# 64-wide self-attention: probability transposes as 64-row tiles into two banks, and the weight fold moved behind the first projections

## The edit

Three things change. The 128x128 transposes of a head pair become sixteen transposes of 64 rows by 128 columns: query rows 0 to 63 go into one bank, rows 64 to 127 into the other, and the two row halves alternate. ScalarE evicts the first bank, VectorE the second, each for both heads, into the places in probsT that the values step expects; so both evictions can start only after the sixteenth transpose. The fold moves in each engine's program from the front to behind the first block's projections, and the DMA of the output bias goes behind that of layer 0's weights, with a semaphore of its own. ORDER and BANKS are new throughout, since the steps are others.

```diff
-                    def turned(r, h2):
-                        yield
-                        T = claim((b.act, b.dve)[h2], k, "pT", r, h2)
-                        pe.wait_ge(*b.dve.at(k, "norm", r, h2))
-                        for kt in range(NT):
-                            for ti in range(NT):
+                    def turned(r):
+                        into = [None] * 2
+                        for h2 in range(2):
+                            yield
+                            if h2 == 0:
+                                into = [claim((b.act, b.dve)[u], k, "pT", r, u) for u in range(2)]
+                            pe.wait_ge(*b.dve.at(k, "norm", r, h2))
+                            for a in range(4):
+                                kt, ti = a // 2, a % 2
                                 c = (h2 * 2 + ti) * N + kt * P
-                                last = tr(T[:, kt * N + ti * P:kt * N + (ti + 1) * P], b.p[:, r % 2, c:c + P])
-                        last.then_inc(*b.pe.mark(k, "T", r, h2))
+                                for u in range(2):
+                                    rows, at = slice(64 * u, 64 * u + 64), (4 * h2 + a) * 64
+                                    last = nc.tensor.transpose(into[u][:, at:at + 64], b.p[rows, r % 2, c:c + P],
+                                                               ident[rows, rows])
+                                    if h2 and a == 3:
+                                        last.then_inc(*b.pe.mark(k, "T", r, u))
...
-                    yield from turned(7, 0)
+                    yield from turned(7)
                     yield from project_out(range(0, 6))
-                    yield from turned(7, 1)
                     yield from values(7)
...
+        def half_turned(b, u):
+            return b.pT[:, :, :].rearrange("p r n -> p (r n)").rearrange("p (a u c) -> p a u c", u=2, c=64)[:, :, u, :]
...
-                        act(b.pT[:, 0, :], bank(s, k, "pT", r, 0)[:, :], ACT.Copy).then_inc(*b.act.mark(k, "pT", r, 0))
+                        act(half_turned(b, 0), bank(s, k, "pT", r, 0)[:, :].rearrange("p (a c) -> p a c", c=64), ACT.Copy).then_inc(*b.act.mark(k, "pT", r, 0))
...
-                        v.tensor_copy(b.pT[:, 1, :], bank(s, k, "pT", r, 1)[:, :]).then_inc(*b.dve.mark(k, "pT", r, 1))
+                        v.tensor_copy(half_turned(b, 1), bank(s, k, "pT", r, 1)[:, :].rearrange("p (a c) -> p a c", c=64)).then_inc(*b.dve.mark(k, "pT", r, 1))
...
-            for part in range(3):
-                yield
-                left, right, _ = fold_job(s, part)
+            def fold_weights():
+                for part in range(3):
+                    yield
+                    left, right, _ = fold_job(s, part)
...
+                    if k == 0:
+                        yield from fold_weights()
...
-                sp.dma_start(out_bias[:, :, :].rearrange("p k d -> p (k d)"),
-                             t["out_bias"].partition_broadcast(P)).then_inc(consts_loaded, 16)
...
                 sp.dma_start(weights[0][:, :], t["weights0"]).then_inc(weights_loaded[0], 16)
+                sp.dma_start(out_bias[:, :, :].rearrange("p k d -> p (k d)"),
+                             t["out_bias"].partition_broadcast(P)).then_inc(bias_loaded, 16)
```

More of the change, by code:

```diff
@@ L75 @@
 ORDER = dict(
[L76 to L133, removed]
+    tensor=("0010100001111110000000000111110001111100000011001011110100110110111001101000110111000110100001100000"
+            "1000101011111011100101000001111111110000100011101001100101001110101100100101101101000001010111110110"
+            "0101010001101011001011101000100010001011111000011111111100011110100101100011110000111101011100111100"
+            "0001111110110101101000101010010000100000110011111111100000000101101100010111110010100110110011001001"
+            "0010111101010000100110101011100101001101000000011000011111001000001111010011000000110010111101001101"
+            "1011100110100011011100011010000110000010001010111110111001010000011111111100001000111010011001010011"
+            "1010110010010110110100000101011111011001010100011010110010111010000001100010110111000111111111000111"
+            "1010010110001111000011110101110011110000011111101101011010001010100100001000001100111111111000000001"
+            "0110110001011111001010011011001100100100101111010100001001101010111001010011010000001010000111111000"
+            "0000111110001100000011001011110100110110111001101000110111000110100001100000100010101111101110010100"
+            "0001111111110000010011100101100101001110101100100101101101000001010111110110010101000110101100101110"
+            "1000000101001011111000011111111100011110100101100011110000111101011100111100000111111011010110100010"
+            "1010010010000000110011111111100000000101101100010111110010100110110011001001001011110101000010011010"
+            "1011100101001101000000100001011111000001001111100010100000110010111101001101101110011010001101110001"
+            "1010000110000010001010111110111001010000011111111100001000111010011001010011101011001001011011010000"
+            "0101011111011001010100011010110010111010000001110000111110000111111111000111101001011000111100001111"
+            "0101110011110000011111101101011010001010100100001000001100111111111000000001011011000101111100101001"
+            "1011001100100100101111010100001001101010111001010011010000"),
@@ new lines @@
+    scalar=("0010011000001001000111100011111000001101001111000111101011100011110000111100001011010110000001001111"
+            "0111110000010111101100000000111100000000011110111110111010101111000001110110100001111101000001101111"
+            "1110001111000011101000111100001111011110001110100110101000101010000011110100100011111000001100111111"
+            "1111100001111110000100000010001010001111100100010111100000001100100000011011110001010000110100111100"
+            "0111101011100011110000111100001011010110000001001111011111000001111100110000000011110000000001111011"
+            "1110111010101111000001110110100001111101000001101111111000111100001110100011110000111101111000111010"
+            "0101101000101010000011110100100011111000001100111111111110000111111000010000001000101000111110010001"
+            "0111100000001001100000110011110001100000110100111100011110101110001111000011110000101101011000000100"
+            "1111011111000001110110110000000011110000000001111011111011101010111100000111011010000111110100000110"
+            "1111111000111100001110100011110000111101111000111010011010100010101000001111010010001111100000110011"
+            "1111111101000111111000010000001000101000111110010001011110000000100110010100001111000110000011010011"
+            "1100011110101110001111000011110000101101011000000100111101111100000111110011000000001111000000000111"
+            "1011111011101010111100000111011010000111110100000110111111100011110000111010001111000011110111100011"
+            "1010011010100010101000001111010100001111100000110011111111111001010111100001000000100010100011111001"
+            "00010111100000"),
@@ new lines @@
+    vector=("0010110001000000110000111011100011001010110110010111111100001101100111000011001101100000100000011010"
+            "1011100111110111100001011111000000000111101101110000000000100010101111111110001011110111110000000101"
+            "0111101000011111110000001111110000001110101010100000000000101010110111111101111101110101110110010110"
+            "1000110101101010101101101101101010000001111110111110001000110000000011111101011001000001111010000011"
+            "1110010011011110111111111010000001111000010000000000111111101100000101111000000011111100000011000010"
+            "1100010011001000011000110010110110100101111111000011001101110000110011011000001000000110101011100111"
+            "1011111000010111110000000001111011011100000000001000101011111111100010111101111100000001010111101000"
+            "0111111100000011111100000011101010101000000000001010101011111110111111011101011101100101101000110101"
+            "1010101011011011011010010000011111101111100001001100000000111111010110010000011110100000111110010011"
+            "0111101111111110100000011110000100000000001111111011000001011110000000111111000000110000101100010001"
+            "1001000110001100101101011001011111110000110011011100001100110110000010000001101010111001111011111000"
+            "0101111100000000011110110111000000000010001010111111111000101111011111000000010101111010000111111100"
+            "0000111111000000111010101000100000000101001011011111110111110111010111011001011010001101011010101011"
+            "0110110110101000001011111011111100000011000000001111110101100100000111101000001111100010110111101111"
+            "1111101000000111100001000000000011111110110000010111100000001111110000001010001011001000110010000110"
+            "0101001011010110100111110110001100110111000011001101100001000000011010101110011110111110000101111100"
```

(121 more changed lines are left out.)

10 lines of the change are left out of this document (removed).

## The computation

```python
# layers 0 and 2, self-attention (layer 2 rotates q and k first)
q = (h @ Wq).reshape(b, n, 16, 64)          # n = 256 tokens
k = (h @ Wk).reshape(b, n, 16, 64)
v = (h @ Wv).reshape(b, n, 16, 64)
sim = einsum('bihd,bjhd->bhij', q, k) * 64 ** -0.5
out = einsum('bhij,bjhd->bihd', softmax(sim), v).reshape(b, n, 1024)
x = out @ Wo + bo + x
# cross-attention of layers 0 and 2: out @ Wo with v = ctx @ Wv; in layer 0 also
# q = h @ Wq with k = ctx @ Wk. The kernel multiplies these weight pairs once, the "fold".
```

## Where the time went without the edit

| what | before |
|---|---|
| time, median of 3 runs (lowest to highest) | 1819.79 us (1813.22 to 1820.05) |
| profiled execution: time, span | 1817.4 us, 1815.5 us |
| mean granted TensorE clock in the span | 0.954 of full speed |
| TensorE busy, weight loads busy | 1541.1 us (85%), 1060.8 us (58%) |
| VectorE busy, ScalarE busy | 1256.6 us (69%), 922.4 us (51%) |
| chain that ended last, by engine | PE 60%, DVE 21%, ACT 9%, issue 5%, DMA 2%, POOL 2% |
| VectorE, mean of one: maxima L1287, division L1308, eviction L1297 | 680 ns, 365 ns, 683 ns |
| ScalarE, mean of one: exponential with its sum read, eviction L898 | 429 + 216 ns, 602 ns |

### Its profile

One profiled execution on the slowest core, in us unless ns is written; L12 is line 12 of the kernel. 1 busy time (PEld: TensorE's weight loads), 2 busy tenths in 40 slices (PEclk: granted clock), 3 DMA queues, 4 the chain that ended last, 5 costly groups with the idle time before them and its releaser, 6 DMA issues.

```text
span 1815.5 us, 32429 instructions
## 1 busy us (share of the span) xinstructions
PE 1541.1 (85%) x11588; PEld 1060.8 (58%) x11588; DVE 1256.6 (69%) x3151; ACT 922.4 (51%) x2735; POOL 316.7 (17%) x454
## 2 busy tenths in 40 slices
PE   6997889888898778977899877997789987899777
PEld 5676366664667446655466745666447773567635
DVE  2877579775487747877448765887745776597764
ACT  2754456344575245643557535474356644465444
POOL 1001032310101114131010111503111010241301
PEclk9999899898999989998999999998899998999789
DMA  8000011100000002010000000201000000010000
GB/s 337 1 10 1 1 53 42 59 1 1 4 1 6 1 1 80 22 60 1 1 4 1 13 1 1 94 7 54 1 1 7 1 1 1 25 70 30 30 1 7
DMA packets 23980, 46.89 MB, mean 26 GB/s; under 512 B 4625, under 2 KB 9489, under 8 KB 23057
## 3 DMA queue, kind: packets, MB, share of 16 engines
q1 hardware_dynamic: 23824, 44.83, 6.6%
HBM read 16.50 MB, written 1.05 MB: 10 GB/s over the span
## 4 chain that ended last, share of the span: by engine, by line
PE 60%; DVE 21%; ACT 9%; issue 5%; DMA 2%; POOL 2%; SPq 0%; DVEq 0%; ACTq 0%; POOLq 0%
PE psum L449 51%; PE psum L452 9%; ACT keys_probs L898 5%; DVE qT L1238 5%; DVE keys_probs L1308 2%; ACT hT L898 1%; DVE negmax L1287 1%; ACT qT L898 1%; DVE x_normed L1151 1%; DMA weights<-in_fold 1%; DVE qT L1263 1%; DVE negmax L1327 1%; DVE x L1382 1%; POOL rstd L1399 1%; DVE keys_probs L1344 1%
## 5 line engine op out<-in xcount | busy, mean ns | idle before, releaser
L898 ACT ACTIVATE keys_probs<-psum,negmax 128x256 f32<-128x256 f32 (+1 forms) x768 | 312.7, 429 | 64.8 <-DVE negmax L1287 36.8
L449 PE MATMUL psum<-hT,weights 128*128 128x256 f32 x1152 | 293.2, 400 | 36.7 <-ACT hT L898 35.1
L449 PEld LDWEIGHTS psum<-hT,weights 128*128 128x128 f32 x1152 | 216.0, 197 | 89.7 <-ACT hT L898 50.2
L1397 POOL TENSOR_SCALAR var_eps<-mean_var 128x2 f32<-128x2 f32 x96 | 21.6, 225 | 1268.2 <-DVE mean_var L1112 1267.7
L898 ACT ACTIVATE keys_probs<-psum 128x512 f32<-128x512 f32 x320 | 167.2, 613 | 136.5 <-PE psum L449 136.2
L452 PE MATMUL psum<-consts,keys_probs 128*128 128x128 f32 x1280 | 186.8, 281 | 16.6 <-DVE keys_probs L1308 10.8
L898 ACT ACTIVATE qT<-psum 128x256 f32<-128x256 f32 (+1 forms) x224 | 100.5, 451 | 188.4 <-PE psum L449 170.0
L449 PE MATMUL psum<-keys_probs,qT 64*64 64x64 f32 (+1 forms) x2048 | 167.8, 336 | 31.6 <-POOL qT L1413 24.0
L1238 DVE TENSOR_REDUCE qT<-psum 128x2 f32<-128x512 f32 x256 | 159.9, 682 | 43.4 <-PE psum L449 43.3
L449 PE MATMUL psum<-weights,qT 128*128 128x128 f32 x1152 | 163.2, 285 | 28.7 <-ACT qT L898 22.5
L452 PEld LDWEIGHTS psum<-consts,keys_probs 128*128 128x128 f32 x1280 | 144.5, 144 | 69.6 <-issue 33.3
(11 more groups left out here) (119 smaller groups left out, 2239.3 us busy)
## 6 DMA issues: line engine op xcount, KB each, us to landing
values<-probsT SPq DMA_DIRECT2D x64, 128.0 KB, 2.0
values<-keys_probs SPq DMA_DIRECT2D x64, 128.0 KB, 2.1
keys_probs<-probsT SPq DMA_DIRECT2D x64, 128.0 KB, 2.0
weights<-in_weights SPq DMA_DIRECT2D x1, 3584.0 KB, 11.2
weights<-in_weights SPq DMA_DIRECT2D x1, 2816.0 KB, 12.9
weights<-in_fold SPq DMA_DIRECT2D x1, 2688.0 KB, 18.9
keys_probs<-keys_probs SPq DMA_DIRECT2D x16, 128.0 KB, 2.1
keys_probs<-in_mod_w SPq DMA_DIRECT2D x1, 1408.0 KB, 6.2
```

The source lines that it names most:

```text
L449: return nc.tensor.matmul(out, lhsT, rhs, start=start, stop=stop)
L898: return nc.scalar.activation(out, in_, func, **kw)
L1397: g_.tensor_scalar(b.ve[:, :], b.mv[:, :, 1], EPS[la], None, ALU.add).then_inc(*b.pool.mark(k, "ve"))
```

## Timing with the edit

The edit cost 1.5% of the run time.

The kernel became slower: 1845.54 us (median of four executions, 1837.04 to 1850.88) against 1817.30 us before, a ratio of 1.0146 with a 95% interval of 1.0114 to 1.0178. The profiled execution is the fastest of the four (1837.04 us), so its numbers show the smaller part of the loss.

A forecast was written before the change was run, and what follows sets the result against it. It took TensorE as nearest its limit, but sharing the 64-wide self-attention's chain with VectorE and ScalarE. 1819.8 - 20 (transposes) - 8 (fold) gave about 1791 us; it predicted 1789 us, range 1758 to 1817.

The forecast's parts named there:

- may give or take several us: Whole kernel: the new order of steps was expected to change the time by several us either way, uncounted in the sum.
- The transposes' price: Head pair's transposes: two half-row ones about 100 ns, sixteen 0.8 us, 0.3 us less; about 40 us of TensorE over 128 pairs.
- The strongest way to be slower that was named: Half-row transposes: stationary loads don't overlap across row groups, sixteen take about 1.9 us, time near 1885 us; no own chance.
- half of the saving, 20 us, reaches the end: Whole kernel: of about 40 us of TensorE saved in the head pairs' transposes, half shortens the time, 20 us.
- this bound, about 3.5 us of VectorE a pair: 64-wide self-attention: VectorE needs about 3.5 us a head pair, so cheaper transposes buy little where both streams are there.
- cost the same, but start later in a pair: Head pair's evictions after the transposes: unchanged cost, later start, no separate term in the sum.
- The fold's place: Kernel start: with the fold behind them, projections fill the wait for its DMA; 8 of some 9 us counted.

## Review

### Why the prediction was wrong

**The main cause.** The new order of steps, with its banks and the fold's place, is 1.5% slower by itself: with exactly the transposes, claims and evictions of before it takes 1.0155 times before's time (1.0098 to 1.0211), and the change as made takes 1.0146 times (1.0114 to 1.0178). The faster transposes, together with the joint eviction that they bring (both evictions wait for the last transpose), give nothing against that: in the new order the kernel took 1845.3 us with whole transposes, each head evicted behind its own four, and 1845.5 us as changed. The prediction had put the order down as something that "may give or take several us" and had it in the sum at nothing; it was about 28 us (0.0155 of 1818), with the fold's place in it, the largest term there is.

Part of the loss goes with TensorE's clock. The mean granted clock was 0.940 to 0.952 in the four executions after and 0.949 to 0.960 in the executions before that it is on record for. The execution after at 0.952 took 1837.0 us, the five before at 0.951 to 0.953 took 1817.6 to 1826.4 us: by that one execution, 11 to 19 us of the 28 remain at a like clock. No run sets the clock apart from the order.

**The transposes' price was nearly right.** The prediction took a pair of half-row transposes at 100 ns, 0.8 us for sixteen, and the saving at 0.3 us a head pair, 40 us of TensorE. Sixteen took 0.64 us on the chain against 1.02 us for eight whole ones, and over the kernel a pair took 97.8/1024 = 96 ns. TensorE's busy time in transposes fell by 49.1 us, and in all by 38.1 us. The strongest way to be slower that was named, stationary loads that don't overlap, didn't happen; the kernel was slower another way. (Its 1.9 us for sixteen is 2.0 us at the 128 ns of the old pace, and the forecast of 1789 us lies 2 us below its own sum without a reason; neither matters here.)

**The step that failed beside it: that half of the saving, 20 us, reaches the end.** Nothing did that stands clear of the intervals. A saving of 0.4 us on 128 pairs was made, and TensorE's idle time rose from 274.4 to 331.9 us. Where both streams are in this attention the chain now runs over VectorE's maxima, divisions and evictions (22.4%, 17.8% and 10.0% of it between 66 and 90 us), and transposes hold 5.5%. The prediction had named this bound, about 3.5 us of VectorE a pair, and then still counted half. The share on the chain did not protect the saving: with whole transposes in the new order they held 15.6% of this stretch, and when they shrank, VectorE's share rose from 33.5% to 50.2% and TensorE's idle time by 34.1 us against 41.3 us saved in transposes.

The order of before, with both evictions held back until the last transposes, hides the saving too, in another way: going from whole to half-row transposes took the kernel from 1913.4 to 1909.8 us, again nothing clear of the intervals. There the transposes became 41.3 us shorter and the rest of TensorE's work, unchanged, about 32.7 us longer, at a mean granted clock of 0.934 in place of 0.951. So it is not the new order alone that hides the saving. In the new order the faster transposes and the joint eviction were never run apart, so there a gain of the one could hide a cost of the other.

**The joint eviction was read as a delay and is a constraint.** The prediction said that the evictions "cost the same, but start later in a pair", and gave it no price. In the old order it has a large one: claiming both banks at a pair's first transpose, with a step or bank of 12 of the 128 pairs and the last pair's second head moved, took 1848.6 us against 1817.3 us, and releasing both evictions only by the last two transposes took 1913.4 us, so 31 us (27 us by the ratio of 1.0150) and 65 us. TensorE's idle time ahead of transposes went from 16.6 to 47.9 and 68.5 us in these. The new order takes the claim without a loss that the runs can tell, and the late release together with the faster transposes (ratios of 1.0155 without the joint claim, 1.0151 with it, 1.0146 with the late release and half rows as well), but it costs about 28 us to have it. That the order is slow because it was laid out for the joint form is the likely reading; the runs show the two prices, not that link.

**The fold's place.** The prediction counted 8 us. The first projections did start 11.0 us earlier, but by the end of the first block 1.2 and 1.1 us of it were left in the two streams. The fold's 96 products now start between 43 and 56 us, inside that block (before between 26 and 33 us), in a stretch where TensorE was already full (25.34 of 26 us busy between 34 and 60 us before). Behind it TensorE waits more: it is idle 7.3 us between 60 and 108 us, where it was idle 2.2 us between 60 and 109 us before. How much of the 10 us is owed to either is not shown, since the fold's place alone was not run in the old order.

**What of the order costs.** Another string of banks alone brought the kernel after from 1845.5 to 1833.4 us, so about 12 of the 28 us were the assignment of banks (ratios of 1.0086 and 1.0146, whose intervals just touch). For the remaining 16 us the runs name no single place. The trace shows the loss in layer 0's self-attention of the second to fourth turn, where both streams' projections go ahead of the first scores and VectorE has little to do. Engine busy time in stretches of 10 us at the second turn's start, after and then before (columns: TensorE, its weight loads, VectorE, ScalarE, GpSimd, granted clock, DMA share, GB/s):

```profile
470.00:480.00 10.00, 6.53 (x29) 5.05 (x27) 3.08 (x16) 2.63 (x6) 3.27 (x6) 0.80 0.09 27
480.00:490.00 10.00, 9.25 (x32) 7.34 (x31) 2.61 (x4) 2.36 (x4) 0.00 (x0) 0.69 0.00 0
490.00:500.00 10.00, 10.00 (x43) 6.78 (x41) 0.85 (x2) 4.03 (x7) 0.00 (x0) 1.00 0.00 0
```

```profile
470.00:480.00 10.00, 9.24 (x51) 7.95 (x51) 4.50 (x19) 3.67 (x8) 3.32 (x7) 1.00 0.05 16
480.00:490.00 10.00, 10.00 (x46) 6.42 (x45) 2.82 (x5) 5.77 (x9) 0.00 (x0) 1.00 0.00 0
490.00:500.00 10.00, 10.00 (x61) 7.95 (x60) 7.67 (x19) 6.74 (x25) 0.00 (x0) 1.00 0.01 2
```

In the last stretch VectorE works 0.85 us after and 7.67 us before. It looks like the cause, and it isn't one that can be mended alone: with the old order put back in just those three blocks (whole transposes) the time from the end of the preceding block to the first scores became 16.3 us shorter over the three, what followed 18.8 us longer, and the kernel took 1843.0 us in place of 1845.3 us. A loss that is seen in one stretch of a trace is not yet owed to that stretch.

### What to carry to other kernels

When an engine's order is fixed step by step, a change that joins two steps' resources (two banks claimed together, two evictions behind one signal) is a change of the order: price the order it needs with the old work in it, before the faster instruction is counted. The share of an instruction on the chain is only an upper bound for what a faster one gives: here transposes held 14.6% of a stretch, and the 49 us saved in them became waits for the next engine in line, or, in another order, slower products at a lower granted clock. And move work forward or back only to where its engine has idle time.

### What the runs showed of the hardware

Half-row transposes ran at 80 ns a pair on the chain (0.64 us for sixteen), against 128 ns for one whole transpose of the same data (1.02 us for eight), a factor of 1.6. Over the kernel it is 96 ns a pair. The Trainium skill, page "TensorEngine Tiling (Array Packing)", section "Theoretical Speedup", gives up to 2 times for a dimension of 64 or less; the trace agrees as far as an upper bound goes. The same page, in "Gotcha 1: PSUM Pressure", says that different row tiles write to different PSUM banks and cannot access the same one at the same time. This form holds two banks at once, and no run here tried one bank. What such a claim can cost is shown: 31 us in the order of before, with the few pairs that had to be moved.

A wait at a turn's start was paid for twice, once as idle time and once in a lower clock behind it. TensorE's instructions after, at the second turn (start, duration, group, idle time and its releaser), and the projections of the same turn before:

```profile
475.64 0.49 PE L457 MATMUL psum<-consts,x_normed 128*128 128x128 f32 x2 [2.72 <-DVE x_normed L1170]
476.88 3.75 PE L454 MATMUL psum<-hT,weights 128*128 128x256 f32 x8 [0.75 <-ACT hT L911]
```

```profile
475.74 7.14 PE L449 MATMUL psum<-hT,weights 128*128 128x256 f32 x32 [0.75 <-ACT hT L898]
```

Eight products take 3.75 us after the idle 2.72 us, 469 ns each, and 7.14 / 32 = 223 ns each before, where TensorE had been busier ahead of them (9.24 us of the 10 us from 470 us, after 6.53 us). The granted clock is 0.50 from 476.9 to 480.4 us after, while the eight ran, which is the level of 1.2 GHz, and 1.00 from 475.8 to 482.8 us before, 2.4 GHz. The Trainium skill, page "TensorE: Matmul & The Clock Gate", Part 1, says that the clock is either half or full, by how busy the engine has lately been; the two paces, a factor of 2.1 apart, agree with it.
